# Criss-cross attention: mixed columns stored column by column, and two steps of column scores on TensorE's two halves

## What was changed

The tile `mixed` was laid out by groups of rows, so that a column was written with strides of one image row; it is now laid out with whole columns in one piece. The addition of the mixed rows reads it with a stride of 96 elements and writes its sum to one of two new tiles, from which the high and low parts are made; `mix_lo` is now two tiles in place of 24.

The gathered columns of an even step lie on partitions 0 to 63 and those of the odd step on 64 to 127, where zeros had been. The two steps' scores are issued alternately, on the upper and the lower 64 rows of TensorE, into four PSUM banks; steps 0 and 1 are issued one after the other. The two turned statistics and the turned factor move to other banks.

```diff
-    mixed = Place(nc, SBUF_BASE, kq_at).tensor("mixed", [P, GR, KC, TOK])
+    mixed = Place(nc, SBUF_BASE, kq_at).tensor("mixed", [P, KC, W, H])
...
-    B_Z, B_PT, B_S, B_NMAX, B_SUM, B_F = (0, 1, 2), 3, (4, 5), 6, 7, 7
+    B_Z, B_PT, B_S, B_NMAX, B_SUM, B_F = (0, 1, 2), 3, (4, 5, 6, 7), 1, 2, 4
...
     def mixed_col(i, s):
-        return mixed[:, :, :, :].rearrange("c g k (r w) -> c w k g r", w=W)[:, i * S + s, :, :, :]
+        return mixed[:, :, i * S + s, :]
...
-            nc.gpsimd.memset(q_cols[i][D:P, :, :], 0.0).then_inc(padded, 1)
-            nc.gpsimd.memset(k_cols[i][D:P, :, :], 0.0).then_inc(padded, 1)
...
+        def gather_cols(u):
+            if u >= 2:
+                pool.wait_ge(col_scores_made, 2 * (u - 1))
+            for part in range(2):
+                cols = slice((2 * u + part) * S, (2 * u + part + 1) * S)
+                half = slice(part * D, (part + 1) * D)
+                nc.gpsimd.tensor_copy(q_cols[u % 2][half, :, :], kq_by_col[D:P, cols, :]).then_inc(q_cols_made, 1)
+                nc.gpsimd.tensor_copy(k_cols[u % 2][half, :, :], kq_by_col[0:D, cols, :]).then_inc(k_cols_made, 1)
...
+        def score_col(i, s):
+            u, half = i // 2, slice((i % 2) * D, (i % 2 + 1) * D)
+            last = nc.tensor.matmul(bank[B_S[i % 4]][0:H, s * L:(s + 1) * L], q_cols[u % 2][half, s, :],
+                                    k_cols[u % 2][half, s, :], start=True, stop=True)
+            if s == S - 1:
+                last.then_inc(col_scores_made, 1)
...
+        def score_two_cols(i):
+            if i % 2:
+                return
+            pe.wait_ge(q_cols_made, i + 2)
+            pe.wait_ge(k_cols_made, i + 2)
+            if i == 2:
+                pe.wait_ge(row_exps_made, GR - 1)
+            if i >= 4:
+                pe.wait_ge(col_scores_masked, i - 2)
+            for s in range(S):
+                score_col(i, s)
+                score_col(i + 1, s)
...
+                nc.vector.tensor_tensor(mix_sum[g % 2][:, :, r * W:(r + 1) * W],
+                                        bank[C_Z[r]][:, 0:KC * W].rearrange("c (k w) -> c k w", k=KC),
+                                        mixed[:, :, :, g * R + r], ALU.add).then_inc(row_added, 1)
...
-            nc.vector.tensor_tensor(mix_lo[g][:, :, :], mixed[:, g, :, :], mix_hi[g % 2][:, :, :].bitcast(FP32),
+            nc.vector.tensor_tensor(mix_lo[g % 2][:, :, :], mix_sum[g % 2][:, :, :], mix_hi[g % 2][:, :, :].bitcast(FP32),
```

More of the change, by code:

```diff
@@ L72, in criss_cross_attention @@
     XA, HL, QR, PC = 6, 4, 4, 3
-    PADS = 6 + XC
+    PADS = 2 + XC
     FIRST = 2
@@ L143, in criss_cross_attention @@
     xo = [c.tensor(f"xo{i}", [P, KC, TOK]) for i in range(2)]
-    mix_lo = [nc.alloc_sbuf_tensor_at(f"mix_lo{g}", [P, KC, TOK], FP32R, offset=SBUF_BASE + 4 * g * KC * TOK)
-              for g in range(GR)]
+    low = Place(nc, LOW_BASE, SBUF_BASE)
+    mix_sum = [low.tensor(f"mix_sum{i}", [P, KC, TOK]) for i in range(2)]
+    mix_lo = [nc.alloc_sbuf_tensor_at(f"mix_lo{i}", [P, KC, TOK], FP32R, offset=LOW_BASE + 4 * i * KC * TOK)
+              for i in range(2)]
     ctx = ExitStack()
     bank = [ctx.enter_context(nc.psum_tensor(f"bank{i}", [P, 512], FP32)) for i in range(8)]
-    A_KQ, A_S, IDLE_A = (0, 1, 4), (2, 3, 7), 5
-    B_Z, B_PT, B_S, B_NMAX, B_SUM, B_F = (0, 1, 2), 3, (4, 5), 6, 7, 7
+    A_KQ, A_S, IDLE_A = (0, 1, 4), (2, 7, 3), 5
+    B_Z, B_PT, B_S, B_NMAX, B_SUM, B_F = (0, 1, 2), 3, (4, 5, 6, 7), 1, 2, 4
     C_Z, C_PT, C_Y = (6, 0, 1, 7), 3, (4, 5, 2)
@@ L278, in mixed_col @@
     def mixed_col(i, s):
-        return mixed[:, :, :, :].rearrange("c g k (r w) -> c w k g r", w=W)[:, i * S + s, :, :, :]
+        return mixed[:, :, i * S + s, :]
     def mixed_bank(s):
-        return bank[B_Z[s]][:, 0:KC * H].rearrange("c (k g r) -> c k g r", k=KC, r=R)
+        return bank[B_Z[s]][:, 0:KC * H].rearrange("c (k h) -> c k h", k=KC)
     block = ctx.enter_context(nc.Block())
@@ L420, in _ @@
         for i in range(2):
-            nc.gpsimd.memset(q_cols[i][D:P, :, :], 0.0).then_inc(padded, 1)
-            nc.gpsimd.memset(k_cols[i][D:P, :, :], 0.0).then_inc(padded, 1)
-        pool.wait_ge(padded, 4)
-        for i in range(2):
             nc.gpsimd.memset(pt_cols[i][L:P, :], 0.0).then_inc(padded, 1)
@@ L433, in _ @@
         pool.wait_ge(kq_kept, GR)
[L434 to L440, removed]
+        kq_by_col = kq[:, :].rearrange("d (h w) -> d w h", w=W)
+        def gather_cols(u):
[6 more added lines that the diff above has]
+                nc.gpsimd.tensor_copy(k_cols[u % 2][half, :, :], kq_by_col[0:D, cols, :]).then_inc(k_cols_made, 1)
+        for u in range(GC // 2):
+            gather_cols(u)
         def normalise_rows(g):
@@ L493, in _, with score_first_cols @@
         pipeline(GR, [(0, project_kq), (-2, score_rows)])
-        def score_cols(i):
-            if i == 0:
-                pe.wait_ge(padded, PADS)
+        def score_col(i, s):
[4 more added lines that the diff above has]
+                last.then_inc(col_scores_made, 1)
+        def score_first_cols(i):
             pe.wait_ge(q_cols_made, i + 1)
             pe.wait_ge(k_cols_made, i + 1)
-            if i >= 2:
-                pe.wait_ge(col_scores_masked, i - 1)
             for s in range(S):
-                last = nc.tensor.matmul(bank[B_S[i % 2]][0:H, s * L:(s + 1) * L], q_cols[i % 2][:, s, :],
-                                        k_cols[i % 2][:, s, :], start=True, stop=True)
-            last.then_inc(col_scores_made, 1)
+                score_col(i, s)
[9 more added lines that the diff above has]
+            for s in range(S):
+                score_col(i, s)
+                score_col(i + 1, s)
         def turn_stats(i):
@@ L526, in mix_cols @@
         def mix_cols(i):
+            if i == 0:
+                pe.wait_ge(padded, PADS)
             pe.wait_ge(pt_cols_made, i + 1)
@@ L570, in _ @@
         pipeline(GC, [(1, within(turn_p_cols, 2, GC)), (1, turn_factor), (0, turn_first_rows),
-                      (0, mix_cols), (1, within(turn_p_cols, 1, 2)), (7, bridge_scores), (6, within(score_cols, 6, 7)),
-                      (7, within(score_cols, 0, 6)), (7, within(score_cols, 7, GC)), (7, turn_stats), (3, bridge_turn),
+                      (0, mix_cols), (1, within(turn_p_cols, 1, 2)), (7, bridge_scores), (7, within(score_first_cols, 0, 2)),
+                      (7, within(score_two_cols, 2, 6)), (6, within(score_two_cols, 6, 8)), (7, within(score_two_cols, 8, GC)),
+                      (7, turn_stats), (3, bridge_turn),
                       (3, within(turn_p_cols, 0, 1))])
@@ L579, in mix_rows @@
                 if g == 0:
-                    pe.wait_ge(*((nmax_t_made, 1), (col_kept[0], GC), (col_kept[1], GC), (factor_t_made, 1))[r])
+                    pe.wait_ge(*((col_scores_masked, GC), (col_kept[0], GC), (col_kept[1], GC), (col_scores_masked, GC))[r])
                 else:
@@ L610, in project_v @@
                 for k in range(KC):
-                    last = nc.tensor.matmul(y, w_v[0][:, k, cols], mix_lo[g][:, k, :], start=False, stop=k == KC - 1)
+                    last = nc.tensor.matmul(y, w_v[0][:, k, cols], mix_lo[g % 2][:, k, :], start=False, stop=k == KC - 1)
                 last.then_inc(projected, 1)
@@ L709, in split_mix_high @@
                 act.wait_ge(projected, (g - 1) * KC)
-            nc.scalar.copy(mix_hi[g % 2][:, :, :], mixed[:, g, :, :]).then_inc(mix_hi_made, 1)
+            nc.scalar.copy(mix_hi[g % 2][:, :, :], mix_sum[g % 2][:, :, :]).then_inc(mix_hi_made, 1)
         pipeline(GR, [(2, within(keep_pt_rows, 1, GR)), (1, split_mix_high)])
@@ L770, in mask_cols @@
             nc.vector.tensor_tensor(p_cols[j % PC][:, at, :],
-                                    bank[B_S[i % 2]][0:H, 0:S * L].rearrange("h (s l) -> h s l", s=S),
+                                    bank[B_S[i % 4]][0:H, 0:S * L].rearrange("h (s l) -> h s l", s=S),
                                     diag[:, :].unsqueeze(1).to_broadcast([H, S, L]), ALU.add).then_inc(col_scores_masked, 1)
@@ L881, in add_rows @@
                     dve.wait_ge(col_kept[s], GC)
+                dve.wait_ge(wv_lo_made, KC)
+            if g >= 2:
+                dve.wait_ge(projected, (g - 1) * KC)
             for r in range(R):
                 dve.wait_ge(row_mixed[r], g + 1)
-                tokens = mixed[:, g, :, r * W:(r + 1) * W]
-                nc.vector.tensor_tensor(tokens, bank[C_Z[r]][:, 0:KC * W].rearrange("c (k w) -> c k w", k=KC), tokens,
-                                        ALU.add).then_inc(row_added, 1)
+                nc.vector.tensor_tensor(mix_sum[g % 2][:, :, r * W:(r + 1) * W],
+                                        bank[C_Z[r]][:, 0:KC * W].rearrange("c (k w) -> c k w", k=KC),
+                                        mixed[:, :, :, g * R + r], ALU.add).then_inc(row_added, 1)
         def split_mix_low(g):
             dve.wait_ge(mix_hi_made, g + 1)
```

(2 more changed lines are left out.)

## The program it belongs to

```python
q, k, v = x @ Wq + bq, x @ Wk + bk, x @ Wv + bv     # x: (8, 96, 96, 512); q, k: 64 channels
sv = einsum('bhwc,bgwc->bhwg', q, k)                # column scores, h == g set to -1e30
sh = einsum('bhwc,bhuc->bhwu', q, k)                # row scores
a = softmax(concatenate([sv, sh], -1), -1)
y = einsum('bhwg,bgwc->bhwc', a[..., :96], v) + einsum('bhwu,bhuc->bhwc', a[..., 96:], v)
return y * gamma + x
```

## Where the time went without the edit

| | |
|---|---|
| median of 3 runs | 513.12 us (512.22 to 581.9) |
| profiled execution, its time | 511.54 us |
| its span on the slowest core | 509.6 us |
| PE busy | 496.1 us (97%) |
| weight loads (PEld) busy | 478.7 us (94%) |
| DVE busy | 312.6 us (61%) |
| ACT busy | 208.4 us (41%) |
| POOL busy | 115.1 us (23%) |
| PE in the chain that ended last | 90% |

### Its profile

One profiled execution on the slowest core, in us unless ns is written; L12 is line 12 of the kernel. 1 busy time (PEld: TensorE's weight loads), 2 busy tenths in 40 slices (PEclk: granted clock), 3 DMA queues, 4 the chain that ended last, 5 costly groups with the idle time before them and its releaser, 6 DMA issues.

```text
span 509.6 us, 11513 instructions; the slowest of 8 cores (506.7 to 509.6 us)
## 1 busy us (share of the span) xinstructions
PE 496.1 (97%) x3575; PEld 478.7 (94%) x3575; DVE 312.6 (61%) x525; ACT 208.4 (41%) x605; POOL 115.1 (23%) x133
## 2 busy tenths in 40 slices
PE   7799999889999999999999999999999999999997
PEld 3688888689999999999999999999999999999997
DVE  3789997778777776565555555444455555554452
ACT  4388897778788888621111111111111111111110
POOL 5456574744434420200000000000000000000000
PEclk9699999999999999999999999999999999999999
DMA  8999875636656659686766766766766766676333
GB/s 214 333 294 298 253 230 194 183 111 172 180 167 173 181 158 239 171 244 206 213 211 209 206 205 204 213 206 207 202 208 202 204 212 216 203 206 199 150 125 123
DMA packets 39752, 103.51 MB, mean 203 GB/s; under 512 B 5648, under 2 KB 11792, under 8 KB 39696
## 3 DMA queue, kind: packets, MB, share of 16 engines
q1 hardware_dynamic: 39696, 102.78, 67.3%
HBM read 80.35 MB, written 22.41 MB: 202 GB/s over the span
## 4 chain that ended last, share of the span: by engine, by line
PE 90%; DMA 3%; DVE 3%; issue 2%; SPq 1%; ACT 1%; DVEq 0%; ACTq 0%
PE bank L587 17%; PE bank L534 14%; PE bank L606 13%; PE bank L607 13%; PE bank L611 13%; PE bank L486 4%; PE bank L472 4%; PE bank L477 3%; PE bank L457 3%; PE bank L475 3%; PE bank L504 3%; DMA xa<-xt 2%; DMA xc<-x 1%; DVE p_cols L770 0%; DVE xa_lo L728 0%
## 5 line engine op out<-in xcount | busy, mean ns | idle before, releaser
L606 PE MATMUL bank<-mix_hi,w_v_hi 128*128 128x384 f32 x384 | 131.5, 342 | 0.0
L607 PE MATMUL bank<-mix_hi,w_v_lo 128*128 128x384 f32 x384 | 129.2, 336 | 0.0
L900 DVE SCALAR_TENSOR_TENSOR xo<-bank,bias_out,xo 128x384 f32<-128x384 f32 x96 | 59.0, 616 | 112.6 <-PE bank L611 110.8
L694 ACT COPY pt_rows<-bank 96x384 f32<-96x384 f32 x24 | 11.4, 475 | 219.4 <-PE bank L457 219.4
L534 PE MATMUL bank<-pt_cols,xc 128*128 128x96 f32 x768 | 91.4, 275 | 0.9 <-DMA xc<-x 0.4
L534 PEld LDWEIGHTS bank<-pt_cols,xc 128*128 128x128 f32 x768 | 88.4, 192 | 1.4 <-issue 1.3
L587 PEld LDWEIGHTS bank<-pt_rows,xr 96*128 96x128 f32 x768 | 88.9, 192 | 0.0
L587 PE MATMUL bank<-pt_rows,xr 96*128 96x96 f32 x768 | 88.9, 274 | 0.0
L611 PE MATMUL bank<-mix_lo,w_v_hi 128*128 128x384 f32 x384 | 82.3, 335 | 0.0
L447 POOL TENSOR_TENSOR e_in<-e_in,factor_t 96x384 f32<-96x384 f32 x24 | 19.9, 831 | 262.9 <-DMA e_in<-row_exps 243.4
L607 PEld LDWEIGHTS bank<-mix_hi,w_v_lo 128*128 128x128 f32 x384 | 72.2, 188 | 0.0
(11 more groups left out here) (64 smaller groups left out, 551.3 us busy)
## 6 DMA issues: line engine op xcount, KB each, us to landing
xc<-x SPq DMA_DIRECT2D x96, 192.0 KB, 2.9
xr<-x SPq DMA_DIRECT2D x96, 192.0 KB, 5.2
xo<-xt SPq DMA_DIRECT2D x24, 768.0 KB, 6.5
out<-xo SPq DMA_DIRECT2D x23, 768.0 KB, 4.1
xa<-xt SPq DMA_DIRECT2D x22, 768.0 KB, 8.4
row_exps<-e_rows SPq DMA_DIRECT2D x24, 144.0 KB, 4.8
e_in<-row_exps SPq DMA_DIRECT2D x24, 144.0 KB, 4.1
xa<-xt SPq DMA_DIRECT2D x8, 192.0 KB, 5.0
```

The source lines that it names most:

```text
L606: nc.tensor.matmul(y, w_v[0][:, k, cols], mix_hi[g % 2][:, k, :], start=k == 0, stop=False)
L607: nc.tensor.matmul(y, w_v[1][:, k, cols], mix_hi[g % 2][:, k, :], start=False, stop=False)
L900: nc.vector.scalar_tensor_tensor(xo[g % 2][:, m, :], bank[C_Y[n % len(C_Y)]][:, 0:TOK], bias_out[:, m:m + 1], xo[g % 2][:, m, :], ALU.add, ...
```

## Measured

About level: a run takes 0.41% less time than it did.

The changed kernel takes 510.66 us against 512.18 us before (medians of 17 runs each). The ratio is 0.9959, with a 95% interval of 0.9949 to 0.9969: 0.41% faster, about 2.1 us (the medians lie 1.5 us apart). A few runs of either kernel, up to 582.92 us, were disturbed; they are left out of all ratios in this document.

The account below looks back on a forecast made before the run. The prediction took TensorE to bound the kernel, with DVE and ACT having slack. It summed 513.1 - 0.4 x 6.4 - 0.5 = 510 us and predicted 510.5 us, range 505 to 515.

Parts of the forecast that it names:

- The mechanism that it thought likelier: Column scores: weight loads of the two halves come one after another, so nothing is gained; side by side got four chances in ten.
- two cases: Whole kernel: near 506.5 us if half-height products run side by side, four chances in ten, and near 512.5 us if not.
- That TensorE sets the end: Column and row stages: TensorE's window is full, so only its time counts unless a slower engine becomes the new wait.
- That the weight loads of the two halves come one after the other, so that nothing is gained: Column scores: loading weights seems to set the pace, 85 ns a score, and half-height loads are no cheaper; saves nothing.
- That side by side is worth half the scores, 6.4 us: Column stage: about 25 remaining steps hold 12.8 us of scores, half of which goes if two products run together.
- That the start would gain 0.5 us: Start of the column stage: the first mixing waits for a copy, and contiguous writes shorten the 823 ns copies; perhaps 0.5 us.
- That strided additions cost nothing: Row stage: 557 ns additions at 823 ns would add 26 us to DVE over 300 us in which it is half idle.

## Looking back

### Why the prediction was right, and which of its steps failed

It forecast 510.5 us (505 to 515), and 510.66 us was measured. The mechanism that it thought likelier did not hold, and the close number is luck: it was a mean of two cases, 506.5 us with the halves side by side and 512.5 us without, and neither is what happens. (Its own terms add up to 506.2, 512.6 and, weighted, 510.0.) It also started from 513.1 us, the median of three runs, where seventeen gave 512.18: taken from there, its gain of 2.6 us would have led to 509.6.

- **That TensorE sets the end** was right. It stayed busy for 25 of 25 us in the middle of the column stage and 175 of 175 us in the row stage. Only at the start of the column stage, below, did another engine's work become the wait. A kernel with the new layout alone, whose 96 copies of mixed columns are 270 to 350 ns shorter, came to a ratio of 0.9982 (0.9963 to 1.0001).
- **That the weight loads of the two halves come one after the other, so that nothing is gained**, held six times in ten, was wrong. The step that failed was reading a common pace (112 ns with 128 weight columns, 85 ns with 96) as one load at a time. Loads into the two halves start 7 ns apart and their products 6 ns apart. Two score records now take the 85 ns of one, and with a pair's two steps issued one after the other instead, twenty steps of the column stage took 69.18 us instead of 66.73. Each half kept the pace of 85 ns a record; the two did not share it. What was right is that half height alone is no cheaper. The Trainium skill, "TensorE: Matmul & The Clock Gate", section "Step-by-step: what each phase is for", says that a load's time goes by the columns and not by the rows; the load records here agree, with a median of 165 ns on 128 rows (column scores before) and 162 ns on 64 (row scores).
- **That side by side is worth half the scores, 6.4 us**, left out the price of a visit. Between full-height products, a visit to half-height weights costs 0.31 us: the first load no longer runs ahead under the product before it, and the way back to full height waits as well. The row scores of the kernel before, on 64 rows, already had this in their records (the second came 160 ns after the first, the next ones 85 ns). A kernel that visits twice for each pair took 69.80 us for those twenty steps, 3.07 us more for ten more visits. So a pair saves 0.51 - 0.31 = 0.20 us, ten pairs 2.07 us instead of 5.1.
- **That the start would gain 0.5 us** was wrong in sign. From the first column scores to the fifth mixing step it took 27.63 us instead of 25.86. The prediction looked only at the copies there, not at a pair that must wait for the gathers of two steps, nor at the clock. From the first column scores to the first mixing, a core that stayed at TensorE's upper clock (2.4 GHz) took 9.25 us, and three such cores of the kernel before took 7.99 to 8.02: about 1.3 of the 1.8 us are that wait. The other 0.5 us went with the lower level (1.2 GHz), at which three cores were behind the first mixing. The clock can cost more: with the first six steps scored one by one on 64 rows it was at the lower level for 17.5 us a core, and the start took 31.12 us; with the same six steps on 128 rows, 2.1 us and 25.97 us.
- **That strided additions cost nothing** was right: 557 ns became 828 (823 had been guessed), DVE had 18 us more to do, and the row stage took 294.43 us instead of 294.44.

The main cause of the outcome: pairs of column scores run side by side and free 0.51 us of TensorE, of which each visit takes back 0.31 us. The column stage wins 3.3 us behind its start, about 0.4 of them from the layout by the run with the layout alone, and the longer start gives 1.8 us back, most of it while a pair waits for two gathers. What remains is 1.5 us in the traces; the seventeen runs put the gain at 0.41%, about 2.1 us.

### What to carry to other kernels

Products on the two 64-row halves do overlap, even short ones with fresh weights each, when they alternate (here into different banks); but count a price for each visit from full height and back (0.31 us here), and put as many products as the buffers allow into one visit. A step that needs two inputs in place of one also starts later: 1.3 us of the gain went there, before the first mixing. Where TensorE has waits, look at the granted clock of that phase before making its products smaller: in the starting phase here, single score steps on 128 rows, half of them zeros, were the fastest (with them the column stage took 116.6 us against 118.1). And a point forecast between two cases says little, even if it is met: the terms have to be checked one by one.

### What the runs showed that was not expected

- A full-height product's weights are loaded under the product before it (the load at 151.837 for the score at 151.919); the first load after a step from 128 to 64 rows starts only with its product (148.811 and 148.813), and the way back costs about as much (182 ns instead of 85). In the kernel before, the row scores show the same step (load 60.860, scores 60.862, 61.022, 61.107).
- Without alternation the halves still overlap where they meet: twelve records took nine places, not twelve.
- The height of a few score products moved the clock. With six steps one by one on 64 rows every core had 13.7 to 20.5 us at the lower level; on 128 rows six of eight cores had none. In the windows of core 2, TensorE was busy for 8.00 of 8 us, idle products among them, at a granted clock of 0.50 with 64 rows, and for 6.46 of 8 us at 1.00 with 128.
